# One search tile counted by either engine, experts' weights by DMA and GpSimd, and a last local attention on own tiles plus one row

### Which function is being tuned?

```python
x = x + attention0(layernorm(x)) + experts(layernorm(x))   # the penalty FF picks which 204 keys a row keeps
#   sorted_idx = argsort(FF_mod); keep the smallest min(203, i + 1), and the diagonal
def experts(x):                                  # 16 experts, the best 8 of each token
    combine = sum(one_hot(topk_idx) * topk_w[..., None], axis=1)
    y = einsum('neh,ehd->ned', silu(x @ w_gate) * (x @ w_up), w_down)
    return einsum('ned,ne->nd', y, combine) + shared(x)
x = x + delta_attention(layernorm(x)) + layers(layernorm(x))
def layers(x):                                   # two of these
    for l in range(2):
        q, k, v = split(shift_token(x) @ wqkv)   # 8 heads of 64, l2norm, rotary
        x = x + local_attention(q, k, v) @ wo    # each query sees itself and the 64 keys before it
        x = x + mlp(layernorm(shift_token(x)))   # shift_token: half of the channels from the row before
```

### Which lines change?

In the search, tile 2 is counted by ScalarE in bits with a unit and by VectorE in the other bits from bit 2 on; the groups of columns are reordered for that. A group of one tile updates its candidate with two operations instead of three, as long as the values stay exact (24 bits). The small operands of the updates are moved to PSUM. The combination weights come as rows, broadcast by 16 DMAs to 64 partitions each, and GpSimd multiplies by them; TensorE's matmul that spread them goes. In the last layer the window stage starts one tile later (base = 1) and computes the one row before the own tiles apart (the functions named edge). Left out of the diff are the places that only pass base or n_tiles on, VectorE's rotary products of the one row (edge_products), which follow the form of those of a tile, and part of the waits.

```diff
+SEARCH_BITS = 31
+UNIT_AT = [2 + n * (SEARCH_BITS - 2) // (2 * PACKS) for n in range(2 * PACKS)]
...
-    BITS = 31
-    ACT_1, ACT_2, DVE_1, DVE_2 = GROUPS = [[7], [6, 5, 2], [4], [3, 1]]
-    ON_ACT = GROUPS[:2]
-    COLUMN = {t: i for i, t in enumerate(sum(GROUPS, []))}
-    FIRST_STEPS = 2
+    BITS = SEARCH_BITS
+    GROUPS = ACT_1, ACT_2, DVE_2, DVE_1 = [7], [6, 5, 2], [3, 1], [4]
+    SHARED = 2
+    SHARED_ON_DVE = tuple(b for b in range(2, SEARCH_BITS) if b not in UNIT_AT)
+    ON_ACT = [ACT_1, ACT_2]
+    COLUMN = {t: i for i, t in enumerate(ACT_1 + ACT_2 + DVE_2 + DVE_1)}
+    EXACT_BITS = 24
...
+    def columns(self, group, bit):
+        i, j = self.COLUMN[group[0]], self.COLUMN[group[-1]] + 1
+        if self.shared_on_dve(bit):
+            if group == self.ACT_2:
+                j -= 1
+            elif group == self.DVE_2:
+                i -= 1
+        return slice(i, j)
+
+    def wait_shared(self, eng, bit):
+        eng.wait_ge(self.cand_dve2 if bit and self.shared_on_dve(bit - 1) else self.cand_act2, bit + 1)
+
+    def act_count(self, act, t, counted):
+        nc, m, i = self.nc, self.m, self.COLUMN[t]
+        nc.scalar.activation(m.junk[:, joff(t):joff(t) + P * (t + 1)], m.pen[:, t, 0:P * (t + 1)], ACT.Sign,
+                             bias=m.candf[:, i:i + 1], scale=-1.0, accum_out=m.count[:, i:i + 1]).then_inc(counted, 1)
 
     def act_bit(self, act, bit):
-        for group in self.ON_ACT:
-            self.act_count(act, group, bit)
+        act.wait_ge(self.cand_act1, bit + 1)
+        self.act_count(act, 7, self.counted_act1)
+        act.wait_ge(self.cand_act2, bit + 1)
+        self.act_count(act, 6, self.counted_act2)
+        self.act_count(act, 5, self.counted_act2)
+        if not self.shared_on_dve(bit):
+            self.wait_shared(act, bit)
+            self.act_count(act, self.SHARED, self.counted_act2)
...
+    def by_halves(self, group, bit):
+        return len(group) == 1 and bit + 2 <= self.EXACT_BITS
...
+            if self.by_halves(group, bit):
+                done.append(self.add(nc.vector.tensor_scalar(self.few[:, c], m.count[:, c], m.want[:, 0, c], -0.5, ALU.is_lt,
+                                                             ALU.add)))
             else:
-                dve.wait_ge(self.step, counted)
-            done.append(self.add(nc.vector.tensor_tensor(m.few[:, c], m.count[:, c], m.want[:, 0, c], ALU.is_ge)))
+                want = self.want[:, 1 if group == self.DVE_2 else 0, c]
+                done.append(self.add(nc.vector.tensor_tensor(self.few[:, c], m.count[:, c], want, ALU.is_ge)))
...
+            if self.by_halves(group, bit):
+                nc.vector.scalar_tensor_tensor(out=m.cand[:, c], in0=self.few[:, c], scalar=value, in1=m.cand[:, c], op0=ALU.mult,
+                                               op1=ALU.add).then_inc(ready[group[0]], 1)
...
+        if self.shared_on_dve(bit):
+            self.wait_shared(dve, bit)
+            self.dve_count(self.SHARED)
...
+                sp.wait_ge(combT_ready, 2)
+                for p in range(PACKS - 1):
+                    for e in range(2):
+                        sp.dma_start(m.combination[p][e * HE0:(e + 1) * HE0, :],
+                                     bcast(m.combT[2 * p + e:2 * p + e + 1, :].unsqueeze(1), 1, HE0, T)
+                                     ).then_inc(row_in[p], 16)
...
-                c.link(nc.vector.tensor_tensor(m.hid[:, half, :], m.ps[:, 2 + half, :], m.silu[:, half, :], ALU.mult))
-                nc.vector.tensor_tensor(m.hid[:, half, :], m.ps[:, 4 + half, :], m.hid[:, half, :],
-                                        ALU.mult).then_inc(hidden_ready, 1)
+                nc.vector.tensor_tensor(m.hid[:, half, :], m.ps[:, 2 + half, :], m.silu[:, half, :], ALU.mult).then_inc(gated, 1)
+
+            @block.gpsimd
+            def _(pool):
+                for n in range(steps - 2):
+                    half, p = n % 2, n // 2
+                    if half == 0:
+                        pool.wait_ge(row_in[p], 32)
+                    pool.wait_ge(gated, n + 1)
+                    nc.gpsimd.tensor_tensor(m.hid[:, half, :], m.hid[:, half, :],
+                                            m.combination[p][:, half * HALF:(half + 1) * HALF], ALU.mult).then_inc(hidden_ready, 1)
...
-                        pe.wait_ge(hidden_ready, wait_hidden)
+                        pe.wait_ge(gated, wait_hidden)
                     x = m.xnT[:, half * HALF:(half + 1) * HALF]
                     nc.tensor.matmul(m.ps[:, 2 + half, :], m.pack[:, s, P:2 * P], x, start=True, stop=True)
-                    nc.tensor.matmul(m.ps[:, 4 + half, :], m.pack[0:E0 + 1, s, 3 * P:4 * P],
-                                     m.combT[0:E0 + 1, half * HALF:(half + 1) * HALF], start=True, stop=True)
...
+def window_stage(nc, m, a, l, base):
+
+    n_tiles = QT - base
+    SEEN = WIN + 1
...
+                    nc.gpsimd.memset(m.edge_oT, 0.0).then_inc(edge_padded, 1)
+                    nc.gpsimd.memset(m.edge_q8, 0.0).then_inc(edge_padded, 1)
+                    nc.gpsimd.memset(m.edge_p[0:H2, :], 0.0).then_inc(edge_padded, 1)
+                    pool.wait_ge(edge_ss_ready, 1)
+                    nc.gpsimd.tensor_scalar(m.edge_n, m.edge_n, 1e-24, None, ALU.max).then_inc(edge_bounded, 1)
+                    pool.wait_ge(edge_bounded, 1)
+                    nc.gpsimd.tensor_tensor(m.edge_n, m.edge_n, bcast(m.minus_half[:], P, H2), ALU.pow).then_inc(edge_rn, 1)
+                    pool.wait_ge(edge_rn, 1)
+                    pool.wait_ge(edge_prod, 1)
+                    nc.gpsimd.tensor_tensor(m.edge_rot, m.edge_rot, bcast(m.edge_n.unsqueeze(2), P, H2, HD2),
+                                            ALU.mult).then_inc(edge_rot, 1)
...
+                def edge_query():
+                    nc.tensor.matmul(m.ps[:, YB, :], m.hT[:, base * P:(base + 1) * P], m.wqkv[:, 0:INNER], start=True,
+                                     stop=True).then_inc(edge_done, 1)
+
+                def edge_turn():
+                    pe.wait_ge(edge_rot, 1)
+                    for p in range(4):
+                        ins = nc.tensor.matmul(m.ps[:, QB, p:p + 1],
+                                               m.edge_rot[:, 2 * p:2 * p + 2, :].rearrange("p h d -> p (h d)"),
+                                               m.ident[:, P - 1:P], start=True, stop=True)
+                    ins.then_inc(edge_turned, 1)
+
+                def edge_scores():
+                    pe.wait_ge(edge_qT, 2)
+                    pe.wait_ge(edge_keys, 1)
+                    for p in range(4):
+                        ins = nc.tensor.matmul(m.ps[0:H2, QB, P:P + SEEN], m.edge_q8[:, p * H2:(p + 1) * H2],
+                                               m.edge_k[:, p, :], start=(p == 0), stop=(p == 3))
+                    ins.then_inc(edge_scored, 1)
+
+                def edge_turn_probs():
+                    pe.wait_ge(edge_probs, 1)
+                    nc.tensor.transpose(m.ps[:, QB, 2 * P:2 * P + H2], m.edge_p[0:H2, :],
+                                        m.ident[0:H2, 0:H2]).then_inc(edge_p_turned, 1)
+
+                def edge_values():
+                    pe.wait_ge(edge_pT, 1)
+                    pe.wait_ge(hc_ready, n_tiles - 1)
+                    nc.tensor.matmul(m.ps[0:H2, OB, :], m.edge_pT, m.va[:, 0, :], start=True,
+                                     stop=True).then_inc(edge_valued, 1)
+
+                def edge_sum():
+                    pe.wait_ge(edge_weighed, 1)
+                    pe.wait_ge(edge_masked, 1)
+                    for p in range(4):
+                        ins = nc.tensor.matmul(m.ps[:, QB, 4 + p:5 + p], m.edge_y[0:H2, p * P:(p + 1) * P],
+                                               m.edge_rs[0:H2, :], start=True, stop=True)
+                    ins.then_inc(edge_summed, 1)
+
+                def edge_out():
+                    pe.wait_ge(edge_oT, 1)
+                    for p in range(4):
+                        ins = nc.tensor.matmul(m.ps[:, QB, 3 * P:4 * P], m.edge_oT[:, p * P:(p + 1) * P], m.wo[:, p, :],
+                                               start=(p == 0), stop=(p == 3))
+                    ins.then_inc(edge_wo, 1)
...
+                        if edge and n == 3:
+                            edge_scores()
+                        if edge and n == 7:
+                            edge_turn_probs()
+                        if edge and n == 9:
+                            edge_values()
...
+                def edge_queries():
+                    act.wait_ge(edge_padded, 3)
+                    act.wait_ge(edge_turned, 1)
+                    for j in range(2):
+                        r = slice(j * HD2, (j + 1) * HD2)
+                        nc.scalar.activation(m.edge_q8[r, :].rearrange("p (a b) -> p a b", b=H2 + 2)[:, :, j:j + 1],
+                                             m.ps[r, QB, 0:4].unsqueeze(2), ACT.Copy).then_inc(edge_qT, 1)
+
```

(139 more changed lines are left out.)

75 lines of the change are left out of this document (53 added, 22 removed).

### Where does the old version spend its time?

How to read it: one execution, slowest core, us unless ns; L and a number is a source line. 1 busy time by engine, 2 the same in 40 slices (tenths; PEclk the granted TensorE clock), 3 DMA queues, 4 the chain that set the end, 5 groups by cost and what they waited for, 6 DMA issues and landing times. The chain is left out here.

```text
span 810.0 us, 15794 instructions; the slowest of 8 cores (802.6 to 810.0 us)
## 1 busy us (share of the span) xinstructions
PE 643.6 (79%) x5976; PEld 414.3 (51%) x5976; DVE 502.8 (62%) x1643; ACT 431.2 (53%) x1000; POOL 73.5 (9%) x113
## 2 busy tenths in 40 slices
PE   4788878865799999999999994775555589667884
PEld 2422222243466767676676653474444267534773
DVE  3589999998866666766666615584313455334642
ACT  2599999995555555555646502324321345334442
POOL 1000000001100000000000001010000422013310
PEclk9977776777899999999999996686555677788885
DMA  4210000000000000000000002000000100030000
GB/s 85 50 27 26 14 26 14 14 20 1 1 12 2 10 11 2 11 1 12 1 2 1 2 0 71 16 2 4 3 4 2 31 1 2 0 115 1 1 1 7
DMA packets 11483, 12.24 MB, mean 15 GB/s; under 512 B 4360, under 2 KB 8848, under 8 KB 11408
## 3 DMA queue, kind: packets, MB, share of 16 engines
q1 hardware_dynamic: 11408, 11.23, 5.3%
HBM read 11.09 MB, written 0.13 MB: 14 GB/s over the span
## 5 line engine op out<-in xcount | busy, mean ns | idle before, releaser
L885 ACT ACTIVATE prob<-prob,nmax 128x512 f32<-128x512 f32 (+7 forms) x128 | 97.7, 765 | 46.9 <-DVE nmax L811 46.9
L811 DVE CUSTOM_DVE_ANT_0 prob<-ps,pen 128x512 f32<-128x512 f32 (+7 forms) x128 | 90.6, 754 | 43.3 <-PE ps L732 43.3
L313 ACT ACTIVATE yT<-pen,cand 128x1024 bf16<-128x1024 f32 (+1 forms) x124 | 114.2, 924 | 1.8 <-DVE cand L332 1.0
L754 PE MATMUL ps<-ident,prob 128*128 128x128 f32 x576 | 81.0, 282 | 14.0 <-DVE pack L798 9.7
L754 PEld LDWEIGHTS ps<-ident,prob 128*128 128x128 f32 x576 | 61.7, 141 | 31.5 <-DVE pack L798 10.7
L822 DVE COPY pT<-ps 128x512 f32<-128x512 f32 (+1 forms) x104 | 65.9, 638 | 18.1 <-PE ps L754 16.4
L339 DVE TENSOR_SCALAR_CACHE_REDUCE yT<-pen,cand 128x640 bf16<-128x640 f32 (+2 forms) x93 | 62.5, 697 | 0.4
L687 POOL COPY w<-rsum 128x128 f32<-128x128 f32 (+1 forms) x48 | 21.8, 455 | 428.2 <-DVE rsum L828 428.2
L732 PE MATMUL ps<-kT,qT 64*128 64x512 f32 (+3 forms) x192 | 41.4, 553 | 7.7 <-DVE nmax L811 4.7
L895 ACT ACTIVATE pT<-ps 128x512 f32<-128x512 f32 (+1 forms) x72 | 38.9, 552 | 14.0 <-PE ps L754 14.0
L555 PE MATMUL ps<-hid,pack 128*128 128x512 f32 x36 | 29.1, 901 | 21.8 <-DVE hid L481 21.7
(11 more groups left out here) (367 smaller groups left out, 1255.8 us busy)
## 6 DMA issues: line engine op xcount, KB each, us to landing
pack<-in_packs SPq DMA_DIRECT2D x9, 256.0 KB, 2.7
wqkv<-in_wqkv SPq DMA_DIRECT2D x2, 768.0 KB, 6.0
srelu<-in_rope SPq DMA_DIRECT2D x2, 512.0 KB, 3.8
wst<-in_qkv_packs SPq DMA_DIRECT2D x4, 192.0 KB, 2.3
wqkv<-in_qkv_packs SPq DMA_DIRECT2D x4, 192.0 KB, 2.4
w<-in_w SPq DMA_DIRECT2D x2, 341.0 KB, 3.0
xp<-in_x SPq DMA_DIRECT2D x1, 512.0 KB, 4.6
wprojT<-in_wprojT SPq DMA_DIRECT2D x1, 512.0 KB
```

The source lines that it names most:

```text
L313: nc.scalar.activation(m.junk[:, joff(t):joff(t) + P * (t + 1)], m.pen[:, t, 0:P * (t + 1)], ACT.Sign, bias=m.candf[:, i:i + 1], scale=-1. ...
L754: ins = nc.tensor.transpose(o, src, m.ident[:])
L811: nc.vector.tensor_tensor_reduce(m.prob[:, n % 2 * 2 + h, at:at + w], m.psf[:, o:o + w], m.pen[:, t, 0:w], 1.0, 3.0e38, ALU.add, ALU.min, ...
L885: nc.scalar.activation(x, x, ACT.Exp, bias=m.nmax[:, q:q + 1], scale=-1.0, accum_out=m.esum[:, q:q + 1]).then_inc(probs_ready, 1)
```

### What were the times without the change?

| what | value |
|---|---|
| time, median of 3 runs | 813.21 us (811.55 to 813.22) |
| the profiled execution | 811.77 us; its slowest core's span 810.0 us, the others 802.6 to 810.0 us |
| mean granted TensorE clock of a core | 0.819 to 0.826 |
| busy over the span | TensorE 643.6, VectorE 502.8, ScalarE 431.2, GpSimd 73.5 us |
| search and experts, 41 to 169 us | TensorE 104.45, VectorE 120.85, ScalarE 126.01, GpSimd 0.00 us; clock 0.74 |
| last window stage, 727 to 787 us | TensorE 47.65, VectorE 33.33, ScalarE 28.45, GpSimd 19.70 us; clock 0.86 |

### What happened to the run time?

Slower: a run takes 11.6% more time than it did.

| | before | after |
|---|---|---|
| median | 812.94 us (811.55 to 813.22) | 907.48 us (904.6 to 907.73) |
| ratio to before | | 1.116, 95% interval 1.113 to 1.119 |
| slowest core's span in the profiled execution | 810.0 us | 905.6 us |
| stretch of the search's counts on that core | 41.4 to 169.0 us | 40.8 to 278.1 us |

The account below looks back on a forecast made before the run. In the threshold search ScalarE and VectorE were both taken to bind, ScalarE first. From 813.2 us, 5.5 us less in the search and 11.3 us in the last window stage gave 796.4 us, 8 chances in 10 for 789 to 804 us.

Parts of the forecast that it names:

- The strongest way to be slower is the 16 broadcast transfers.: Search: 16 transfers in series at 2.7 us take 43 us, delaying packs; unit 4 20 us late, 817 us; slower: 0.06.
- I count 5.5 us: Threshold search: ScalarE gives up 11 counts of tile 2, 6.6 us; with waits between engines once a bit, 5.5 us saved.
- That leaves 11.3 us: Last window stage: one tile fewer saves 17.85 us, the one row's serial pieces cost 6.5 us, leaving 11.3 us saved.

### Why was the prediction wrong?

The prediction was 796.4 us, from a median before of 813.2 us; measured were 907.5 us. The main cause: the combination weights' rows are each copied to 64 partitions by a DMA that reads one partition of SBUF 64 times. Such a transfer of 256 KB takes 9.26 us, where one of the same size out of 64 partitions takes 1.3 us (206 GB/s), and the reloads of the experts' weights (the packs) stand behind all 16 in the same queue. The search, whose engines also pass the units, stood still for 118 us. With only the source of these transfers moved to 64 partitions (its numbers are then wrong, its work is the same) the kernel took 791.2 us, with the rows read from HBM 791.4 us.

**"The strongest way to be slower is the 16 broadcast transfers."** The prediction set this beside its sum as a rival, with a chance of 0.06 for slower. The mechanism was named right: the rows in series, the packs behind them, a unit (half a pair of experts) late. Its size was the step that failed. It was priced at 2.7 us a transfer, the landing time of a pack of equal size, 43 us in all. The pack's time was the wrong row to price by: it comes from HBM into 128 partitions, and the new transfers leave one partition. The 16 took from 46 to about 185 us, 139 us; unit 2 came 12 us late, as GpSimd waited for the first rows, and unit 4 another 106 us, instead of 20 us. The page "SBUF — State Buffer" of the Trainium skill, section "Door 1: The DMA port swizzle", tells that DMA bandwidth goes by how many of SBUF's 16 ports the partitions reach, and gives 27.6 GB/s for partitions 0 to 3, one port; the 26 to 29 GB/s of this trace and its groups of four agree. The same page's section "Can I just issue two DMAs to hit both halves?" says that two concurrent DMAs serialize. This trace agrees but for the few microseconds at the three changes: the 16 transfers took 139 us, where 16 times 9.26 us would be 148 us.

**The order in the queue.** With the packs issued between the rows instead of behind them the kernel took 858.5 us (one run): that order takes back 49 us of the loss, and the other 67 us are the transfers' own length, as the kernel with the same order as in the change and fast rows took 791 us.

**"I count 5.5 us" less in the search.** Too low, and the reason given only half held. With the stall removed the last count begins 8 us earlier than before. Between the kernels without and with the share, both with GpSimd's products, it moved by 6.6 us, all of the time of the 11 counts that ScalarE gives up, where the prediction took 1.1 us off for waits between the engines. But VectorE has room for these 11 counts only since the second product of each unit, 0.69 us, left it: with the share and VectorE's products as before, the search took as long as before (the kernel 797.6 us, all by the window stage); with the products on GpSimd and no share it gained 2 us (794.2 us). Two full engines that wait for each other once a bit yield only when both are relieved. The prediction added their reliefs up, and it held only because both parts were in the change.

**"That leaves 11.3 us" in the last window stage.** One tile fewer, 17.85 us, less 6.5 us for the pieces of the one row: it held within its size. The first tile with the row's pieces took 20.4 us instead of 17.85, and from the last tile's first shift to the last addition passed 18.0 us instead of 14.0, so the row cost 6.4 us, though at another granted clock. From the issue of that layer's weights to that of the output 83.4 us became 69.6 or 73.3 us, 13.8 or 10.1 us less. The two values are two granted clocks in the same execution, the same work at 0.80 on one core and at 0.73 on another:

```profile
831.10:900.80 69.70, 52.00 (x259) 40.00 (x259) 32.48 (x97) 29.11 (x75) 18.72 (x20) 0.80 0.03 10
```

```profile
830.10:903.40 73.30, 56.12 (x259) 42.05 (x259) 32.31 (x97) 29.25 (x75) 18.75 (x20) 0.73 0.03 9
```

These are windows over that stretch, of two cores of the kernel after; TensorE is busy for 52.0 and 56.1 us of it. The slowest core sets the time, so the lower clock counts in the total.

The sum without the failed step: 8 us in the search and 10 to 14 us in the window stage are 18 to 22 us, where 16.8 us were forecast; the kernel with rows from HBM measured 19 us less than the kernel before on its chip. The stall of 118 us turned that into 94.5 us more. The chance of 0.06 for slower was too small for a step whose price had no row.

### What carries over to other kernels?

Price a DMA by a row with the same kind of source and destination, not by its bytes: 64 copies out of one partition took 9.3 us where 256 KB took 1.3 us from 64 partitions and 1.1 us from HBM. Here the broadcast over partitions was better staged through HBM (one write of 64 KB), and bulk transfers should not stand in the same queue ahead of one that the next step waits for. Where two engines are both full and wait for each other, relieve both, and look at each relief alone before adding them up.

### What did the runs show of the hardware?

- The DMA engines showed 0.87 to 0.95 busy while they moved 28 to 31 GB/s: a high busy share there is no sign of a high rate. With rows out of 64 partitions they were 0.98 busy at 206 GB/s. Busy and clock of the kernel after, before, in and behind the stall (columns as in the windows above):

```profile
46.00:64.20 18.20, 3.63 (x8) 1.36 (x8) 15.78 (x76) 16.37 (x33) 0.00 (x0) 0.71 0.95 28
64.20:193.00 128.80, 14.69 (x20) 5.66 (x21) 11.15 (x54) 12.23 (x26) 4.97 (x4) 0.53 0.87 31
193.00:278.00 85.00, 53.28 (x84) 20.08 (x82) 80.91 (x405) 85.00 (x178) 15.21 (x12) 0.78 0.07 19
```

- Reads out of the same four partitions shared 26 to 29 GB/s, as means over 26 to 36 us. The rate rose, to 41 to 60 GB/s for 4 to 6 us, only where the source passed into the next four.
- TensorE's clock fell to a mean of 0.53 in the stall, near the lower of its two levels (1.2 of 2.4 GHz), while it stood idle; from 86 to 156 us it was 0.50. It came back to 0.78 in the search behind it, where it costs nothing as TensorE isn't the limit.
- ScalarE's counts became a little longer in most kernels in which GpSimd multiplies and the updates' small operands lie in PSUM: 1160 ns for 1024 columns with rows from HBM, 1184 ns in the kernel after behind the stall, against 1137 ns before and with the units put back. They differ from core to core there (1141 to 1184 ns in the kernel after). With the packs issued between slow rows, which has both as well, they took 1137 to 1141 ns, so the two together do not suffice, and the cause stays open.
- GpSimd's product of 128x512 took 1.27 us, VectorE's 0.69 us. VectorE's own times did not grow beside it: 684 ns for its product and 739 ns for the count of 512 columns, as before (684 and 740 ns).
